# Expert tiles transposed by DMA and counted to 71, and two scalings of attention moved from VectorE to ScalarE

## The chip, the core and the metric

One core of a Trainium2 chip runs the whole program. The metric is device time in microseconds (us). Five engines work side by side and meet at semaphores: TensorE (PE) for matmuls, with PEld for its weight loads, VectorE (DVE), ScalarE (ACT), GpSimd (POOL), and SyncE (SP), which here only issues DMAs. A difference of less than 0.2% can't be told from no change in runs of this kernel.

## What is computed

One decoder layer over x of 64 sequences of 128 tokens with 256 features, with a context of the same shape. It has three blocks, each followed by a residual sum and a layer norm:

```python
# 1: gated linear scan
h    = exclusive_scan(sigmoid(log_decay), (x @ B_w.T) @ C_w.T)
x    = layernorm(x + sigmoid(x @ gate_w.T + gate_b) * h)
# 2: attention against the context
Sim  = (x @ w1)[:, :, None] + (ctx @ w2)[:, None, :] + (x * w3) @ ctx.T + b_sim
A    = softmax(Sim, axis=2);  hq = A @ ctx
Batt = softmax(max(Sim, axis=2), axis=1);  hc = Batt @ x
x    = layernorm(x + concat(x, hq, x * hq, x * hc) @ W_qv + b_qv)
# 3: one shared expert, and the best 2 of 8 experts for each token
x    = layernorm(x + shared(x) + sum over 2 of weight * expert(x))
# expert(x) = (silu(x @ w1) * (x @ w3)) @ w2, hidden width 512
```

## The kernel before, in words

Each engine runs a program of its own, written out in order; the Python code only writes these programs. The order is thus the order of the code, and what makes an engine wait is a semaphore.

**Attention stage (the first 615 us).** The 64 sequences are taken in 32 pairs, and `STEPS` is a software pipeline: in step i the engines do the gated scan of pair a = i, attention of pair b = i - 1, the output projection (`qv`) and second norm of pair c = i - 2, and the router of pair d = i - 3. In each odd d the ranks of four sequences are computed as well, which is extra work in every other step. In the attention of a pair, PE forms `sim_ps`, DVE the row maxima, ACT `aexp` = exp with its row sums `rsum` (L574), DVE the reciprocals `rinv` (L772) and the scaled rows, in place (L775, `anorm_s`). PE waits for `anorm_s` and transposes the rows (L1077). Further on the same is done with one row for each sequence: ACT makes `erow` and its sum `vsum` (L583), DVE `vinv` (L814) and the 2x2 matrix `vdiag`, which is the identity scaled by it (L816), and PE multiplies by it (L1091). After `erow` in ACT's program stands `x1` of pair a (L589), the first norm, which PE transposes at L989. POOL's program has in each step: four scatters of router rows to `expert_rows` in memory (L497), a part of the weights' split into two fp16 numbers (`unit_lo`, L487, in the first 27 steps), the residual sum `x1pre` (L506), the small operations of the first norm (L466 to L473), a second `unit_lo`, the second norm and a subtraction (L514).

**Tile stage (from 657 us to 1260 us).** Each token's row was scattered into the region of its expert, in two halves of fp16 (hi and lo: 4 blocks of 128 columns), with two words behind them, its number and its best expert. A region is read in tiles of TR = 256 rows, `NT` tiles in all: 64 for the 16384 rows, and room for the rows that don't fill a tile. `tile_row` and `tile_e` hold where a tile starts and whose weights it takes; a tile past the last one needed is computed too, and its rows go to places that nothing reads. `tiles_loop` writes a ring of `TU` = 4 steps: some steps are written out, the rest is a loop of 4 steps. Step t on PE is: 8 transposes of tile t into `txT_ps` (L1176), the second projection of tile t - 1 (`up`, L1125, 24 matmuls), the down projection of tile t - 2 (L1189, 24 matmuls), the first projection of tile t (`up`, 24 matmuls). ACT copies `txT_ps` into `txT` (L647) for the projections, DVE makes the destinations' flags from the two words (L916, L919), and POOL adds them (L524) and scatters the results (L529). SP loads tile t when tile t - 2 has been transposed and its destinations are made (L439 to L441); before the stage, PE computes the shared expert for `FILL` = 4 pairs.

**Last stage (from 1260 us).** PE computes the shared expert for the 28 pairs left, and the other engines gather, sum and norm.

## Time and profile before

| | us |
|---|---|
| median of 3 runs (1511.24 to 1514.04) | 1513.52 |
| the profiled execution, whole | 1512.1 |
| its span, first to last instruction | 1510.3 |
| PE busy in it | 1408.6 (93%) |
| DVE busy | 868.5 (58%) |
| ACT busy | 688.9 (46%) |
| POOL busy | 612.0 (41%) |

The mean granted TensorE clock is 0.977 of full speed. All times of rows are positions or durations in the profiled execution. Rows of the timeline show start, duration, engine, line, operation, output and input, count, and in brackets how long the engine was idle before and who released it. Neighbouring matmuls overlap in the rows, since they are pipelined: what a group costs PE is the distance from its start to the next group's start. The page of the profile lists the shares of engines over the whole span; the stages differ, so the windows below are read one by one.

### The profile page before, as it was taken

To read this page: it belongs to the slowest core of one execution; us is meant where nothing else is said; L and a number is where in the kernel's file an instruction comes from. 1 tells how busy PE (TensorE), PEld (TensorE's weight loads), DVE (VectorE), ACT (ScalarE), POOL (GpSimd) and SP (SyncE) were. 2 spreads that over 40 slices of the span, in tenths; PEclk is the share of its full clock that TensorE was granted. 3 is DMA by queue.
4 is the path that set the end of the run, shared out by engine and by line. 5 is a ranking of instruction groups with operands and counts; after the bars stand their busy time and mean duration, and the time that the engine had idled before them with its cause. 6 is when DMAs were issued, how large, how long until landed. Compare 5 with 4: busy or idle time off the path is not lost.

```text
span 1510.3 us, 34539 instructions
## 1 busy us (share of the span) xinstructions
PE 1408.6 (93%) x11590; PEld 1211.9 (80%) x11591; DVE 868.5 (58%) x1970; ACT 688.9 (46%) x1136; POOL 612.0 (41%) x883
## 2 busy tenths in 40 slices
PE   2799999999999997789999999999999997999995
PEld 1587777777777886578888888888888886888885
DVE  3467677776777664544444444444444444776667
ACT  0466655566555543234444444444444442444443
POOL 0346666666666554302222222222222223444444
PEclk9799999999999998899999999999999999999998
DMA  7344454455544421411212121212121223555553
GB/s 201 91 135 149 149 165 150 148 156 146 165 151 131 127 95 61 134 49 58 69 56 70 56 69 56 69 57 68 56 69 57 68 84 133 169 168 164 165 175 119
DMA packets 119374, 168.35 MB, mean 111 GB/s; under 512 B 13932, under 2 KB 79090, under 8 KB 119282
## 3 DMA queue, kind: packets, MB, share of 16 engines
q1 hardware_dynamic: 97522, 122.97, 28.2%
q0 software_dynamic: 13056, 35.80, 6.1%
q10 hardware_dynamic: 8704, 8.39, 1.6%
q8 instruction: 54, 0.88, 0.3%
q14 instruction: 38, 0.31, 0.1%
HBM read 101.93 MB, written 65.18 MB: 111 GB/s over the span
## 4 chain that ended last, share of the span: by engine, by line
PE 58%; POOL 22%; issue 14%; DMA 2%; DVE 2%; SPq 1%; ACT 1%; POOLq 0%; DVEq 0%
PE ps L1125 35%; PE ps L1189 13%; POOL expert_rows L497 8%; PE ps L1143 5%; POOL wall L487 3%; POOL nrm L469 3%; POOL area L514 2%; POOL area L506 2%; PE ps L1176 2%; POOL nrm L473 1%; POOL nrm L466 1%; POOL nrm L471 1%; PE ps L1018 1%; DMA area<-in_wunits 1%; PE ps L1024 0%
## 5 line engine op out<-in xcount | busy, mean ns | idle before, releaser
L1125 PE MATMUL ps<-area,wall 128*128 128x256 f16 x4992 | 578.1, 274 | 12.6 <-DVE area L887 7.0
L1125 PEld LDWEIGHTS ps<-area,wall 128*128 (+1 forms) x4992 | 486.4, 98 | 71.4 <-issue 11.6
L1189 PE MATMUL ps<-wall,area 128*128 x1728 | 200.5, 273 | 3.3 <-DVE area L929 1.1
L932 DVE SCALAR_TENSOR_TENSOR area<-area,ps 128x1024 f32<-128x1024 f32 x72 | 87.9, 1221 | 200.2 <-ACT area L659 200.1
L1189 PEld LDWEIGHTS ps<-wall,area 128*128 128x128 f16 x1728 | 167.5, 98 | 27.4 <-issue 8.2
L524 POOL TENSOR_TENSOR dest<-second,area 128x2 uint32<-128x2 uint32 x72 | 13.9, 193 | 402.4 <-ACT area L655 366.0
L529 POOL DMA_INDIRECT expert_out<-area,dest x144 | 139.9, 972 | 82.9 <-POOL dest L524 52.2
L651 ACT CAST area<-area 128x1024 f16<-128x1024 f32 x72 | 75.2, 1045 | 174.7 <-DVE area L926 174.7
L497 POOL DMA_INDIRECT expert_rows<-area,posr x128 | 126.1, 985 | 36.7 <-issue 35.7
L659 ACT ACTIVATE area<-ps 128x1024 f32<-128x1024 f32 x72 | 73.7, 1024 | 141.9 <-PE ps L1125 141.9
L929 DVE TENSOR_TENSOR area<-area 128x1024 f16<-128x1024 f32 x72 | 88.2, 1225 | 81.2 <-ACT area L651 81.2
L540 POOL TENSOR_TENSOR area<-area 128x1024 f16<-128x1024 f32 x28 | 59.6, 2128 | 118.1 <-ACT area L626 118.1
L926 DVE SCALAR_TENSOR_TENSOR area<-ps,area 128x1024 f32<-128x1024 f32 x72 | 88.1, 1224 | 28.8 <-PE ps L1125 28.8
L1143 PE MATMUL ps<-wall,area 128*128 128x256 f16 x768 | 89.1, 273 | 4.2 <-POOL area L540 3.1
L1143 PEld LDWEIGHTS ps<-wall,area 128*128 128x128 f16 x768 | 75.0, 98 | 13.4 <-POOL area L540 3.4
L775 DVE TENSOR_SCALAR area<-area,rinv 128x128 f32<-128x128 f32 x64 | 84.9, 1365 | 1.1
L487 POOL TENSOR_TENSOR wall<-area,wall 128x512 f16<-128x512 f32 x54 | 62.8, 1162 | 47.6 <-ACT wall L554 47.1
L887 DVE SCALAR_TENSOR_TENSOR area<-area,ps 128x1024 f32<-128x1024 f32 x32 | 39.0, 1220 | 69.2 <-ACT area L621 69.1
L1018 PE MATMUL ps<-area 128*128 128x256 f32 x256 | 67.8, 411 | 9.6 <-DVE area L727 9.6
L1004 PE MATMUL ps<-area 128*128 128x256 f32 x256 | 74.2, 413 | 0.0
L647 ACT COPY area<-ps 128x1024 f16<-128x1024 f16 x72 | 72.5, 1007 | 1.5 <-PE ps L1176 1.5
L761 DVE TENSOR_REDUCE nsmax<-ps 128x2 f32<-128x256 f32 x32 | 13.6, 424 | 103.4 <-PE ps L1046 103.4
(161 smaller groups left out, 2265.2 us busy)
## 6 DMA issues: line engine op xcount, KB each, us to landing
area<-expert_rows SPq DMA_DIRECT2D x72, 258.0 KB, 2.8
area<-expert_out SPq DMA_DIRECT2D x64, 256.0 KB, 4.1
area<-in_wunits SPq DMA_DIRECT2D x54, 256.0 KB, 2.9
area<-in_xT SPq DMA_DIRECT2D x32, 256.0 KB, 3.0
area<-in_x SPq DMA_DIRECT2D x32, 256.0 KB, 2.8
area<-in_cT SPq DMA_DIRECT2D x32, 256.0 KB, 3.4
area<-in_ctxt SPq DMA_DIRECT2D x32, 256.0 KB, 3.0
x_rows<-area SPq DMA_DIRECT2D x32, 256.0 KB, 2.1
```

What stands on the lines that cost most here:

```text
L487: g.tensor_tensor(wall[:, u, 1, :], stage[u % 4], wall[:, u, 0, :], ALU.subtract).then_inc(wlo_s, 1)
L497: pool.indirect_dma_start(out=xs[:, :], out_offset=bass.IndirectOffsetOnAxis(ap=posr[:, e // 2 % 2, e % 2 * 4 + n:e % 2 * 4 + n + 1], axis=0),
L529: pool.indirect_dma_start(out=ys[:, :], out_offset=bass.IndirectOffsetOnAxis(ap=dest[:, o.slot(TU), h:h + 1], axis=0), in_=two(tyb[o.slot( ...
L651: s_.copy(thT[b.slot(2)][:, 0, :], th32).then_inc(thi_s, 1)
L775: last = v.tensor_scalar(two(aexp)[:, s, :], two(aexp)[:, s, :], rinv[:, s:s + 1], None, ALU.mult)
L926: v.scalar_tensor_tensor(out=th32, in0=u_ps, scalar=WSCALE ** -2, in1=tthg, op0=ALU.mult, op1=ALU.mult).then_inc(th32_s, 1)
L929: v.tensor_tensor(thT[b.slot(2)][:, 1, :], th32, thT[b.slot(2)][:, 0, :], ALU.subtract).then_inc(tlo_s, 1)
L932: v.scalar_tensor_tensor(out=tthg, in0=tthg, scalar=1.0, in1=g_ps, op0=ALU.add, op1=ALU.mult).then_inc(thg_s, 1)
L1018: last = mm(bp_ps[:, s, :], part(xT_sb[a % 2], ch, s), gm[:, ch, D:2 * D], start=ch == 0, stop=ch == DC - 1)
L1125: last = mm(acc_ps[:, hch * TR:(hch + 1) * TR], wunit(e, w * DC + ch, pw, hch * P, (hch + 1) * P), xT[:, at:at + TR], start=ch == 0 and k ...
L1143: last = mm(two(cy_ps[q % 2])[:, s, :], chT[q % 2][:, pa, at:at + P], wdown(SH, hch, pw), start=hch == 0 and k == 0, stop=hch == HC - 1 an ...
L1189: last = mm(ty_ps[:, h, :], thT[c.slot(2)][:, pa, at:at + P], wdown(ec, hch, pw), start=hch == 0 and k == 0, stop=hch == HC - 1 and k == 2)
```

## The change

- `NT` is 71 instead of 72. As 71 is not a multiple of 4, `tiles_loop` writes out the last three tiles behind the loop, which then has 16 turns instead of 17.
- A tile is no longer loaded as rows and transposed by PE. SP issues for each tile one DMA for the two words behind each row (`tmeta`, 8 bytes for each of 256 rows), and four DMAs with `transpose=True`, each of which brings 256 rows by 128 columns of fp16 into a quarter of `txT`. PE's transposes, the `txT_ps` bank and ACT's copy go. `tmeta` and `txT` have four buffers, where `trow` and `txT` had two, and a tile may be loaded from the time when the second projection of the tile four before it is done.
- The softmax rows are scaled by `rinv` on ACT, in two activations behind the exponentials, instead of on DVE.
- `vdiag` is made by ACT behind `erow`, instead of by DVE.

```diff
@@ -26,7 +26,7 @@
 TR = 2 * P
-NT = NSEQ * L * TOPK // TR + E
+NT = NSEQ * L * TOPK // TR + E - 1
 REGION = NSEQ * L + TR
...
@@ -225,8 +224,8 @@
         r = Arena(area, f.at, AREA)
-        trow = [r.take(2 * XW).rearrange("p (h n) -> p h n", h=2) for _ in range(2)]
-        txT = [r.take(W2).bitcast(F16) for _ in range(2)]
+        tmeta = [r.take(4).rearrange("p (h n) -> p h n", h=2) for _ in range(4)]
+        txT = [r.take(W2).bitcast(F16) for _ in range(4)]
         tthg = r.take(2 * H)
...
@@ -301,7 +300,7 @@
                     step(j, off)
-            for s in range(NT, NT + depth):
+            for s in range(NT // TU * TU, NT + depth):
                 step(s // TU, s % TU)
@@ -436,10 +435,14 @@
                 row = sp.value_load(tile_row[0:1, bass.ds(t.n, 1)], min_val=0, max_val=ROWS - TR)
-                wait(sp, tT_mm, t.n - 1)
-                wait(sp, dest_s, t.n - 1)
-                sp.dma_start(trow[t.slot(2)], xs[bass.ds(row, TR), :].rearrange("(h p) d -> p h d", h=2)) \
-                    .then_inc(t_in[t.slot(2)], 16)
+                wait(sp, dest_s, t.n - 3)
+                sp.dma_start(tmeta[t.slot(4)], xs[bass.ds(row, TR), D:D + 2].rearrange("(h p) d -> p h d", h=2)) \
+                    .then_inc(t_in[t.slot(4)], 16)
+                wait(sp, tu_mm, t.n - 3)
+                for k in range(2 * DC):
+                    sp.dma_start(txT[t.slot(4)][:, k * TR:(k + 1) * TR],
+                                 xs[bass.ds(row, TR), k * P // 2:(k + 1) * P // 2].bitcast(F16), transpose=True) \
+                        .then_inc(t_in[t.slot(4)], 16)
             tiles_loop(sp, tiles, TU, 0)
@@ -447,7 +450,7 @@
             for i in range(2):
-                sp.wait_ge(t_out[i], 32 * (NT // 2))
+                sp.wait_ge(t_out[i], 32 * ((NT + 1 - i) // 2))
             for q in range(3):
@@ -522,7 +525,7 @@
                     g.tensor_tensor(dest[:, t.slot(TU), :], second[:, t.slot(2), :],
-                                    trow[t.slot(2)][:, :, D].bitcast(U32), ALU.add).then_inc(dest_s, 1)
+                                    tmeta[t.slot(4)][:, :, 0].bitcast(U32), ALU.add).then_inc(dest_s, 1)
                 if o.real:
@@ -574,6 +577,10 @@
                     last.then_inc(aexp_s, 1)
+                    act.wait_ge(rinv_s, b + 1)
+                    for s in range(2):
+                        last = s_.activation(two(aexp)[:, s, :], two(aexp)[:, s, :], ACT.Copy, scale=rinv[:, s:s + 1])
+                    last.then_inc(anorm_s, 1)
                 if real(b):
@@ -582,6 +589,8 @@
                                   accum_out=vsum[:, 0:1]).then_inc(verow_s, 1)
+                    act.wait_ge(vinv_s, b + 1)
+                    s_.activation(vdiag[:, :], ident[0:2, 0:2], ACT.Copy, scale=vinv[:, 0:1]).then_inc(vdiag_s, 1)
                 if real(a):
@@ -641,10 +650,6 @@
                 t, b, c = (Tile(j, off - k) for k in range(3))
-                if t.real:
-                    act.wait_ge(tT_mm, t.n + 1)
-                    wait(act, tu_mm, t.n - 1)
-                    s_.copy(txT[t.slot(2)], txT_ps).then_inc(tT_s, 1)
                 if b.real:
@@ -770,10 +775,6 @@
                     v.reciprocal(rinv[:, :], rsum[:, :]).then_inc(rinv_s, 1)
-                    dve.wait_ge(rinv_s, b + 1)
-                    for s in range(2):
-                        last = v.tensor_scalar(two(aexp)[:, s, :], two(aexp)[:, s, :], rinv[:, s:s + 1], None, ALU.mult)
-                    last.then_inc(anorm_s, 1)
                 if real(a):
@@ -812,8 +813,6 @@
                     v.reciprocal(vinv[:, :], vsum[:, :]).then_inc(vinv_s, 1)
-                    dve.wait_ge(vinv_s, b + 1)
-                    v.tensor_scalar(vdiag[:, :], ident[0:2, 0:2], vinv[:, 0:1], None, ALU.mult).then_inc(vdiag_s, 1)
                 if real(c):
@@ -910,13 +909,13 @@
                 if t.real:
-                    dve.wait_ge(t_in[t.slot(2)], t.turn(2) * 16 + 16)
+                    dve.wait_ge(t_in[t.slot(4)], t.turn(4) * 80 + 80)
                     wait(dve, dest_s, t.n - 1)
                     wait(dve, second_s, t.n)
-                    v.tensor_scalar(padno[:, :], trow[t.slot(2)][:, :, D + 1], float(E),
+                    v.tensor_scalar(padno[:, :], tmeta[t.slot(4)][:, :, 1], float(E),
                                     tile_f[:, bass.ds(t.n, 1)], ALU.is_ge, ALU.mult).then_inc(padno_s, 1)
                     dve.wait_ge(padno_s, t.n + 1)
-                    v.scalar_tensor_tensor(out=second[:, t.slot(2), :], in0=trow[t.slot(2)][:, :, D + 1],
+                    v.scalar_tensor_tensor(out=second[:, t.slot(2), :], in0=tmeta[t.slot(4)][:, :, 1],
                                            scalar=tile_f[:, bass.ds(t.n, 1)], in1=padno[:, :],
@@ -1168,16 +1167,9 @@
                     loaded[off] = first_unit(t)
-                    pe.wait_ge(t_in[t.slot(2)], t.turn(2) * 16 + 16)
-                    wait(pe, tT_s, t.n)
-                    for h in range(2):
-                        row = trow[t.slot(2)][:, h, 0:D].bitcast(F16)
-                        for k in range(2 * DC):
-                            last = tr(txT_ps[:, k * TR + h * P:k * TR + (h + 1) * P], row[:, k * P:(k + 1) * P], ident_h[:, :])
-                    last.then_inc(tT_mm, 1)
                 if b.real:
                     wait(pe, th32_s, b.n)
-                    up(u_ps, loaded[off - 1] if off >= 1 and t.real else first_unit(b), 1, txT[b.slot(2)]).then_inc(tu_mm, 1)
+                    up(u_ps, loaded[off - 1] if off >= 1 and t.real else first_unit(b), 1, txT[b.slot(4)]).then_inc(tu_mm, 1)
                 if c.real:
@@ -1190,9 +1182,9 @@
                 if t.real:
-                    pe.wait_ge(tT_s, t.n + 1)
+                    pe.wait_ge(t_in[t.slot(4)], t.turn(4) * 80 + 80)
                     wait(pe, thg_s, t.n)
-                    up(g_ps, loaded[off], 0, txT[t.slot(2)]).then_inc(tg_mm, 1)
+                    up(g_ps, loaded[off], 0, txT[t.slot(4)]).then_inc(tg_mm, 1)
             tiles_loop(pe, tiles, TU, 2)

             pe.wait_ge(thg_s, NT)
```

SP's program inside the loop of tiles, one step, before; `expert_rows` is the memory that holds the scattered rows, `area` the buffers:

```order
L438 TENSOR_LOAD tile_row
L438 ISA x2
L288 REGISTER_ALU
L441 ISA [waits dest_s,tT_mm]
L441 DMA area<-expert_rows 128x2x258
```

and after:

```order
L437 TENSOR_LOAD tile_row
L437 ISA x2
L287 REGISTER_ALU
L439 ISA [waits dest_s]
L439 DMA area<-expert_rows 128x2x2
L443 ISA [waits tu_mm]
L443 DMA_TRANSPOSE area<-expert_rows 128x256
```

The last two rows come four times in each step, the later three without the wait. One DMA of rows became one of words and four that transpose, and the wait for PE's transposes became one for the second projection.

PE's program at the start of a turn of the loop of tiles, before:

```order
L1165 TENSOR_LOAD tile_e
L1165 ISA x2
L1171 ISA
L1176 MATMUL ps<-ident_h,area 128x128 [waits tT_s,t_in0]
L1176 MATMUL ps<-ident_h,area 128x128 x7
L288 REGISTER_ALU
L1165 ISA [waits th32_s]
L1165 TENSOR_LOAD tile_e
L1165 ISA x2
L1125 ISA
L1125 MATMUL ps<-area,wall 128x256 x2
```

and after:

```order
L1164 TENSOR_LOAD tile_e
L1164 ISA x2
L287 REGISTER_ALU
L1164 ISA [waits th32_s]
L1164 TENSOR_LOAD tile_e
L1164 ISA x2
L1124 ISA
L1124 MATMUL ps<-area,wall 128x256 x2
```

The eight transposes between two loads of an expert's number are gone, so the two loads now stand side by side.

ACT's program in one step of the attention stage, before:

```order
L574 ACTIVATE area,rsum<-ps,nsmax 128x128 [waits aT_mm,vcol_s]
L574 ACTIVATE area,rsum<-ps,nsmax 128x128
L580 COPY area<-ps 128x256 [waits hq_mm,aT_mm]
L583 ACTIVATE erow,vsum<-ps,nvmax 2x128 [waits pc_mm,nvmax_s]
L589 ACTIVATE area<-area,nrm 128x256 [waits hc_mm,nb1_s]
```

and after:

```order
L577 ACTIVATE area,rsum<-ps,nsmax 128x128 [waits aT_mm,vcol_s]
L577 ACTIVATE area,rsum<-ps,nsmax 128x128
L582 ACTIVATE area<-area,rinv 128x128 [waits rinv_s]
L582 ACTIVATE area<-area,rinv 128x128
L587 COPY area<-ps 128x256 [waits hq_mm,aT_mm]
L590 ACTIVATE erow,vsum<-ps,nvmax 2x128 [waits pc_mm,nvmax_s]
L593 ACTIVATE vdiag<-ident,vinv 2x2 [waits vinv_s]
L598 ACTIVATE area<-area,nrm 128x256 [waits hc_mm,nb1_s]
```

Two scalings now stand ahead of the copy of the transposed rows, and one small activation, which waits for DVE's `vinv`, stands ahead of `x1`.

## Rows read from the trace of the kernel before

**Rows 1.** Windows: us, busy PE, PEld, DVE, ACT, POOL (instructions), clock, DMA share, GB/s.
```profile
240.00:330.00 90.00, 86.95 (x579) 70.60 (x579) 64.59 (x195) 51.56 (x115) 60.90 (x84) 1.00 0.50 158
510.00:560.00 50.00, 50.00 (x339) 41.64 (x338) 33.05 (x119) 24.13 (x56) 28.05 (x42) 1.00 0.33 101
800.00:1000.00 200.00, 199.19 (x1911) 178.06 (x1910) 95.63 (x120) 85.05 (x95) 51.03 (x71) 1.00 0.20 63
```

**Rows 2.** Waits, 60 to 500 us: waiter, releaser, total, times, longest.
```profile
PE ps L1077 <- DVE area L775: 13.5, 22, 0.8
```

**Rows 3.** Timeline of PE in the attention stage.
```profile
296.78 0.44 PE L1077 MATMUL ps<-ident,area 128*128 128x128 f32 x2 [0.60 <-DVE area L775]
...
313.83 0.44 PE L1077 MATMUL ps<-ident,area 128*128 128x128 f32 x2 [0.61 <-DVE area L775]
...
319.10 0.66 PE L989 MATMUL ps<-ident,area 128*128 128x128 f32 x4
...
331.25 0.44 PE L1077 MATMUL ps<-ident,area 128*128 128x128 f32 x2 [0.61 <-DVE area L775]
...
502.82 0.38 PE L1077 MATMUL ps<-ident,area 128*128 128x128 f32 x2
507.67 0.65 PE L989 MATMUL ps<-ident,area 128*128 128x128 f32 x4
519.04 0.38 PE L1077 MATMUL ps<-ident,area 128*128 128x128 f32 x2
524.26 0.66 PE L989 MATMUL ps<-ident,area 128*128 128x128 f32 x4
```

**Rows 4.** Timeline of DVE and POOL in the same pair.
```profile
310.48 0.16 DVE L772 RECIPROCAL rinv<-rsum 128x2 f32<-128x2 f32 x1
310.67 3.10 DVE L775 TENSOR_SCALAR area<-area,rinv 128x128 f32<-128x128 f32 x2
316.89 0.15 DVE L814 RECIPROCAL vinv<-vsum 2x1 f32<-2x1 f32 x1 [0.52 <-ACT erow L583]
312.22 1.27 POOL L506 TENSOR_TENSOR area<-area 128x512 f32<-128x512 f32 x1
329.64 1.27 POOL L506 TENSOR_TENSOR area<-area 128x512 f32<-128x512 f32 x1
```

**Rows 5.** Timeline of ACT in the same pair; below, the first activation of the program.
```profile
309.98 0.36 ACT L574 ACTIVATE area<-ps,nsmax 128x128 f32<-128x128 f32 x1
316.67 0.19 ACT L583 ACTIVATION_READ_ACCUMULATOR erow<-ps,nvmax 2x1 f32 x1
316.76 1.07 ACT L589 ACTIVATE area<-area,nrm 128x256 f32<-128x256 f32 x2
...
L546 ACT ACTIVATE decay<-decay x1: 204/204/204, 6.2 to 6.2; 128x2 f32<-128x2 f32 x1
```

**Rows 6.** PE in the tile stage; below, its sequencer's loads of experts' numbers, in ns.
```profile
656.98 0.62 PE L1176 MATMUL ps<-ident_h,area 128*128 128x128 f16 x8 [1.63 <-ACT area L631]
658.79 2.79 PE L1125 MATMUL ps<-area,wall 128*128 128x256 f16 x24 [1.19 <-ACT area L647]
...
910.26 0.61 PE L1176 MATMUL ps<-ident_h,area 128*128 128x128 f16 x8
910.71 2.78 PE L1125 MATMUL ps<-area,wall 128*128 128x256 f16 x24
...
L1165 PEldq TENSOR_LOAD <-tile_e x126: 296/298/492, 656.1 to 1257.3; - x126
```

**Rows 7.** The loads of tiles: SP's issue in ns (min/median/max), and time to landing.
```profile
L441 SPq DMA_DIRECT2D area<-expert_rows x72: 377/378/408, 643.7 to 1236.2; - x72
...
DMA to landing us min/median/max: 2.6/2.8/3.2
```

**Rows 8.** SP's DMA queue, 800 to 1000 us: packets, MB, share of 16 engines.
```profile
q1 hardware_dynamic: 6528, 6.34, 12.0%
```

More of the change, by code:

```diff
@@ L105, in build @@
         apow_ps, gm_ps = bank(6)[:, 0:D], [bank(7)[:, 0:D], bank(5)[:, 0:D]]
-        txT_ps = bank(0).bitcast(F16)
         g_ps, u_ps = bank(1, 2), bank(3, 2)
@@ L250, in build @@
         spare_out, pad_out = sems("spare_out pad_out")
-        t_in = [sem(f"t_in{i}") for i in range(2)]
+        t_in = [sem(f"t_in{i}") for i in range(4)]
         t_out = [sem(f"t_out{i}") for i in range(2)]
@@ L274, in build @@
         cnti_s, table, table_s, wexp_s, wt_s, gw_s = sems("cnti_s table table_s wexp_s wt_s gw_s")
-        tT_mm, tT_s, tg_mm, tu_mm, tth_s, thg_s, th32_s, thi_s, tlo_s, ty_mm, ty_s, padno_s, second_s, dest_s = sems(
-            "tT_mm tT_s tg_mm tu_mm tth_s thg_s th32_s thi_s tlo_s ty_mm ty_s padno_s second_s dest_s")
+        tg_mm, tu_mm, tth_s, thg_s, th32_s, thi_s, tlo_s, ty_mm, ty_s, padno_s, second_s, dest_s = sems(
+            "tg_mm tu_mm tth_s thg_s th32_s thi_s tlo_s ty_mm ty_s padno_s second_s dest_s")
         cg_mm, cu_mm, cyp_mm, cth_s, cthg_s, ch32_s, chi_s, clo_s, ysh_s = sems(
```

## Prediction

> **What bounds the kernel now.** I read the windows first, since the three stages differ. In the tile stage PE is busy 199.2 of 200 us at full clock, while DVE is busy 96, ACT 85 and POOL 51 [rows 1]. PE there issues 1911 instructions in 200 us; a tile has 80 (8 transposes and 3 times 24 matmuls), so a tile takes 200 / (1911 / 80) = 8.37 us. Whatever leaves PE's program there is time saved, unless something else comes to need more than PE. In the attention stage PE is busy 87 of 90 us [rows 1], and the waits name one thing that stops it in 22 pairs: L1077, the transposes of the softmax rows, waits for DVE's scaling L775, 0.61 us at a time [rows 2]. The timeline shows why DVE is late: the reciprocal starts at 310.48, the two scalings at 310.67, and these take 3.10 us; they end just as POOL's L506 ends, at 312.22 + 1.27 = 313.49 [rows 4]. So the scaling is held up while POOL works, and PE with it.
>
> **Attention, the scaling of the rows.** DVE loses the 3.10 us; ACT gains two activations of 128 columns from SBUF. The nearest row is the exponential over the same 128 columns, 0.36 us [rows 5]; with the reciprocal done at 310.64 the scaled rows are there at about 310.7 + 0.7 = 311.4, against a start of L1077 at 313.83. Behind the exponentials ACT had nothing to do until PE had transposed the scaled rows, so nothing is queued behind the new activations that could have run earlier. Even at three times that price they are done before PE comes. The stall goes. Its size in distances: L1077 to L1077 is 17.05 and 17.42 us in turn, mean (331.25 - 296.78) / 2 = 17.24; in the part without the stall it is 16.22, and for the step with the ranks I read L989 to L989, 16.59 [rows 3]. PE alone would thus need 16.41 a pair, 0.83 less.
>
> The Trainium skill, "ScalarE: Activation LUTs", Rules for kernel authors, tells one to multiply on VectorE and not on ScalarE. By that rule the move would cost; the rows of this trace have 1.55 us for a scaling on DVE here and 0.36 for an activation of that width on ACT, so here the row decides against it.
>
> **What is late next.** POOL. Its chain from the transposes of `x1` to the next `x1` is: L989 at 319.10, then ACT's second norm, POOL's subtraction, four scatters, a `unit_lo`, and L506, which ends at 329.64 + 1.27 = 330.91, 11.8 us later; from the end of L506 to `x1` done is 316.76 + 1.07 - 313.49 = 4.3 us [rows 3 to 5]. With 0.1 for semaphores the round takes 16.25 us, and nothing in it waits for L1077. It had 1 us of room in a period of 17.24 and has 0.2 in one of 16.41. Now `vdiag` is put into it: ACT's `erow` is done at 316.86 and `x1` started at once; now ACT waits for `vinv`, which ends at 316.89 + 0.15 = 317.04, and runs a small activation, 0.20 us by the first activation of the program, at most 0.36 [rows 4, 5]. So `x1` starts about 0.6 us later, and the round of the step with ranks becomes 16.9; in the other step the row maxima come 0.7 us earlier on DVE, and it is some 16.3. The mean is (16.9 + 16.3) / 2 = 16.6, and what the pair gains 17.24 - 16.6 = 0.64. Bounds: 0.83, if the round is hidden, and 0, if it takes all of it (or 0.2 below, were the small activation three times as long). Over 22 pairs I take 0.64 x 22 = 14, and 1 us for the first pair, whose scaling is slow too: 15 us, range 0 to 19. In the last pairs, without stall, nothing changes.
>
> **One tile less.** A tile takes 8.37 us before and 8.37 - 0.45 after (next part): 7.9 us. The tile left out is one that is computed for nobody, at the end of the row of tiles, so it is taken off the path in full. That 16 turns and three steps written out take the place of 17 turns costs nothing that the rows show.
>
> **Transposes off PE.** From L1176 to L1125 is 910.71 - 910.26 = 0.45 us for the eight transposes [rows 6], 72 times: 32.0 us. The first tile also waits for ACT's copy: 658.79 - 656.98 - 0.45 = 1.4 us [rows 6], which goes. Against this, PE's sequencer loads an expert's number in 0.30 us [rows 6], and at the start of a turn two loads now stand side by side with no transposes between them. At most the 0.45 us of cover is missing, 17 times 0.45 = 7.6 us; but the sequencer ran ahead of PE before, and taking the transposes off it saves it time as well. I take 1 us. ACT's copy (1 us a tile) and DVE's program get shorter or stay, and with 85 to 96 us busy in 200 they have room at 7.93 us a tile. POOL's scatters are untouched. This part: 32.0 + 1.4 - 1 = 32.4 us, if the tiles arrive in time.
>
> **Do they?** The load of tile t may begin when the second projection of tile t - 4 is done, which is early in step t - 3, and is needed by the first projection at the end of step t: about 7.9 x 3 - 2.6 + 5.2 = 26 us of room. Latency is hidden: a whole tile of rows landed in 2.8 us [rows 7]. What matters is the rate: the five DMAs of a tile must take less than 7.93 us of the engines together, or PE waits for the rest in each tile. The trace has no transposing DMA. From below: the rows' 258 KB took 0.120 x 200 / 24 = 1.0 us of all 16 engines [rows 8]. By pieces: 6528 packets took 0.120 x 16 x 200 = 384 us of engine time, 59 ns each, mostly of 1 KB [rows 8]. Four quarters of 256 rows are 1024 pieces of 256 bytes, and the words 256 of 8 bytes; if a small piece costs no more than a large one, that is 1280 x 59 / 16 = 4.7 us a tile. From above: each transposing DMA lands only when the one before has, at 2.8 us each as a tile does now, with the words' 2.8 us in the same row: 14 us. I take 4.7, as it is worked out from the same reads on the same queue, and it is hidden. SP's issues are 0.38 us each [rows 7], 1.9 for five, hidden too.
>
> The Trainium skill speaks against it in one place: "VectorE: DVE Perf Modes", The three transpose paths, has 1309 ns for 128x128 in bf16 by the DMA crossbar against 390 ns on TensorE. If these added up, 8 blocks would be 10.5 us a tile, and the result 1458 + 71 x (10.5 - 7.93) = 1640 us. "DMA: Bandwidth & Descriptors", Latency and other measured facts, has 261 GB/s for one kernel's transposes, which would be 1.0 us a tile, hidden. No row here shows either.
>
> **The sum.** 15 + 7.9 + 32.4 = 55.3 us. On the profiled execution, 1512.1 - 55.3 = 1456.8; the median of the runs is 1.4 us above it, so 1458 us, 3.7% less.
>
> **Rivals.**
> (a) The transposing DMAs become the bound of the tile stage, and the kernel is slower. The place is the wait of PE for `t_in` ahead of the first projection; the price is 71 x (X - 7.93), with X the time of a tile's DMAs. The 55.3 us are used up at X = 7.93 + 55.3 / 71 = 8.7 us. With four transposes one after another at 2.8 us and the words beside them, X = 11.2 and the time is 1458 + 232 = 1690 us; the upper end, 14, gives 1889. For it: the trace has no such DMA, and a transpose writes each piece over 128 partitions. Against: 2.8 us is a latency from issue to landing, and up to four tiles are in flight; the engines are busy 20% of the time there [rows 1].
> (b) The same with X between 7.93 and 8.7, say 8.3: 1458 + 26 = 1484 us. Faster still.
> (c) The attention part gives nothing, since POOL's round with `vdiag` in it is as long as the old period: 1473 us. For it: the round has 0.2 us of room. Against: DVE has 3 us less to do in each pair, and the wait itself was of PE for DVE.
> (d) The transposes were hidden on PE anyway, so only the tile and the attention count: 1458 + 32 = 1490 us. Against: PE starts each group 0.45 us later with them [rows 6], and is busy all the time.
>
> **Chances.** Forecast, all hidden, 1448 to 1466: 0.66. (a) 0.18. (b) 0.05. (c) 0.08. (d) 0.02; 0.01 is left for no change. Within the forecast the attention part moves the time by -4 to +8 and the loads by up to +6. The range starts at 1447; upward it takes in (c), (b) and (d) and ends at 1496, and leaves out (a). Faster by more than 0.2%, about what can be told from no change: 0.66 + 0.05 + 0.08 + 0.02 = 0.81. Within: 0.01. Slower: 0.18.
>
> **What would show it.** Right: the first projection of a tile follows the down projection at once, tile after tile at 7.9 us, PE busy all through, and no wait for a DMA from `expert_rows`; L1077's successor waits for nobody; pairs at about 16.6 us; and PE waits a little at L989 or L1091 in steps with ranks. Wrong: a wait of PE in each tile for the transposed quarters (rival a or b), with the DMA share of the tile stage near 1 or the landing time far above 10 us; pairs still at 17.2 us (c).

## The result, and the profile after

The changed kernel takes 1455.67 us (median of 4 runs, 1453.78 to 1456.81) against 1513.39 us of the kernel before in runs beside it: a ratio of 0.962, with a 95% interval of 0.9603 to 0.9636. The forecast was 1458 us, the range 1447 to 1496. The profiled execution took 1455.16 us with a span of 1453.2, against 1512.1 and 1510.3 before; the mean granted clock is nearly the same, 0.973 against 0.977.

The windows of the kernel after, to be read beside [rows 1] (same columns: length, busy time of PE, PEld, DVE, ACT and POOL with instructions, clock, DMA share, GB/s):

```profile
240.00:330.00 90.00, 90.00 (x610) 74.79 (x608) 46.20 (x182) 61.62 (x140) 62.17 (x88) 1.00 0.50 156
800.00:1000.00 200.00, 198.83 (x1805) 175.04 (x1803) 100.03 (x127) 66.63 (x75) 53.33 (x75) 1.00 0.27 66
```

In the attention stage PE is now busy for the whole 90 us, DVE 18 us less and ACT 10 more. In the tile stage a tile has 72 instructions on PE, so it takes 200 / (1805 / 72) = 7.98 us, against the 7.93 that the forecast used. ACT lost its copies of the transposed rows. The clock is 1.00 in both windows, which is the level of 2.4 GHz, as before, so the gain is work that left PE and waits that went, not a faster clock.

PE's timeline in the tile stage after (start, length, engine, line, operation, and in brackets the idle time and what ended it), across the end of one turn of four tiles:

```profile
856.05 2.79 PE L1181 MATMUL ps<-wall,area 128*128 x24 [0.19 <-issue]
858.67 5.40 PE L1124 MATMUL ps<-area,wall 128*128 128x256 f16 x48
863.91 2.78 PE L1181 MATMUL ps<-wall,area 128*128 x24
...
882.25 5.58 PE L1124 MATMUL ps<-area,wall 128*128 128x256 f16 x48
888.02 2.79 PE L1181 MATMUL ps<-wall,area 128*128 x24 [0.19 <-issue]
```

Nothing stands between the groups of matmuls. L1181 to L1181 is 7.86 us inside a turn, and a whole turn is 888.02 - 856.05 = 31.97 us, so the start of a turn costs 31.97 - 4 x 7.86 = 0.53 us. The same reading before, from four starts of the down projection L1189 (the first and the last are a turn apart, the two between them two tiles):

```profile
854.86 2.79 PE L1189 MATMUL ps<-wall,area 128*128 x24
863.17 2.78 PE L1189 MATMUL ps<-wall,area 128*128 x24
...
879.78 2.78 PE L1189 MATMUL ps<-wall,area 128*128 x24
888.40 2.79 PE L1189 MATMUL ps<-wall,area 128*128 x24
```

A tile inside a turn takes (879.78 - 863.17) / 2 = 8.305 us there, a turn 888.40 - 854.86 = 33.54, so the start of a turn cost 33.54 - 4 x 8.305 = 0.32 us.

All that PE waits for between 645 and 1200 us is one row (waiter, what released it, total, times, longest):

```profile
PE ps L1181 <- issue: 3.3, 16, 0.3
```

No wait for a DMA from `expert_rows` is there. The 57.1 us that the span lost fall into three places. From the start to the first matmul of the tile stage it is 656.98 - 637.00 = 20.0 us; 1.2 of these lie ahead of the first L989, where the diff changes nothing that I can name; in the profiled executions of all the kernels here that point lies anywhere between 43.8 and 46.0 us, so the 1.2 is no effect of the change that could be told from chance. The tile stage itself, from there to the first matmul of the last stage, went from 607.2 to 569.5 us, 37.7 less. The last stage grew by 0.5.

Now the DMAs of the tile stage after, from 800 to 1000 us: the queue (packets, MB, share of 16 engines), to be read beside [rows 8], and SP's timeline of its issues.

```profile
q1 hardware_dynamic: 35600, 6.62, 18.3%
```

```profile
800.25 4.98 SPq L443 DMA_TRANSPOSE area<-expert_rows  x4
806.16 0.39 SPq L439 DMA_DIRECT2D area<-expert_rows  x1
808.11 4.98 SPq L443 DMA_TRANSPOSE area<-expert_rows  x4
```

The queue moved 5.5 times as many packets for nearly the same bytes, and its share only rose from 12.0% to 18.3%. That is 0.183 x 16 x 200 = 586 us of engine time for 35600 packets, 16.5 ns each (186 bytes each on average). With 25.07 tiles in the window, which is 1420 packets for each, a tile's DMAs take 586 / 16 / 25.07 = 1.46 us of all 16 engines. SP issues four transposes in 4.98 us, though, 1.14 us for each DMA by the medians, where a plain one took 0.38 [rows 7]. So the five DMAs of a tile keep SP for 4.98 + 0.39 = 5.4 us of its 7.86. SP has its own loads of registers besides, and what is left over shows as its wait for the second projection (700 to 1200 us: in total, times, longest):

```profile
SPq L443 <- PE ps L1124: 87.2, 57, 1.7
```

That is 87.2 us in some 62.6 tiles, so SP has about 1.4 us of room in a tile. It is the next bound of this stage, and it is nearer than the DMA engines.

Last, DVE, ACT and POOL in one pair of the attention stage after, to be read beside [rows 4] and [rows 5]:

```profile
299.28 0.16 DVE L777 RECIPROCAL rinv<-rsum 128x2 f32<-128x2 f32 x1
299.47 0.69 ACT L582 ACTIVATE area<-area,rinv 128x128 f32<-128x128 f32 x2 [0.24 <-DVE rinv L777]
301.02 1.27 POOL L509 TENSOR_TENSOR area<-area 128x512 f32<-128x512 f32 x1
305.71 0.29 ACT L593 ACTIVATE vdiag<-ident,vinv 2x2 f32<-2x2 f32 x1 [0.22 <-DVE vinv L815]
305.92 1.07 ACT L598 ACTIVATE area<-area,nrm 128x256 f32<-128x256 f32 x2
```

The scaled rows are done at 299.47 + 0.69 = 300.16, before POOL begins its L509 at 301.02; PE takes them at 301.86 without a wait. L1076 stands at 285.63, 301.86 and 318.55, so a pair takes 16.46 us, against 17.24 before [rows 3]. One by one, the step without ranks went from 17.05 to 16.22 us and the step with them from 17.42 to 16.69; PE waits for nobody between 60 and 500 us.

### The profile page after: what moved, and what is told of

The parts are those of the page before. It is cut to its first block, busy times and chain, and to the rows that moved or that the text cites. A ratio compares the mean times of both kernels' runs of the same rounds, so it can differ in the third digit from the quotient of the medians.

```text
span 1453.2 us, 33376 instructions
## 1 busy us (share of the span) xinstructions
PE 1368.7 (94%) x10942; PEld 1172.5 (81%) x10943; DVE 758.8 (52%) x1869; ACT 647.5 (45%) x1157; POOL 609.8 (42%) x880
## 4 chain that ended last, share of the span: by engine, by line
PE 58%; POOL 23%; issue 14%; DVE 2%; DMA 2%; SPq 1%; ACT 1%; POOLq 0%; DVEq 0%; ACTq 0%
PE ps L1124 36%; PE ps L1181 13%; POOL expert_rows L500 8%; PE ps L1142 5%; POOL wall L490 4%; POOL nrm L472 3%; POOL area L517 3%; POOL area L509 2%; POOL nrm L474 1%; POOL nrm L476 1%; POOL nrm L469 1%; PE ps L1017 1%; PE ps L1023 0%; DMA area<-in_wunits 0%; SPq L365 0%
## 5 line engine op out<-in xcount | busy, mean ns | idle before, releaser
L1124 PE MATMUL ps<-area,wall 128*128 128x256 f16 x4944 | 564.1, 274 | 12.8 <-DVE area L886 7.3
L1124 PEld LDWEIGHTS ps<-area,wall 128*128 (+1 forms) x4944 | 483.3, 98 | 77.8 <-issue 16.9
L1181 PE MATMUL ps<-wall,area 128*128 x1704 | 197.8, 273 | 4.4 <-issue 3.3
L1181 PEld LDWEIGHTS ps<-wall,area 128*128 128x128 f16 x1704 | 165.2, 98 | 28.2 <-issue 9.1
L750 DVE BATCH_NORM_STATS2 bn<-area 128x6 f32<-128x256 f32 x128 | 48.2, 418 | 82.7 <-POOL area L509 81.5
L472 POOL TENSOR_TENSOR nrm<-nrm,mhalf 128x2 f32<-128x2 f32 x96 | 67.4, 702 | 7.6 <-POOL nrm L469 0.2
```

The costliest lines, as they stand in the source:

```text
L472: g.tensor_tensor(nrm[:, 1, :], nrm[:, 0, :], mhalf[:, :], ALU.pow).then_inc(rs_s, 1)
L1124: last = mm(acc_ps[:, hch * TR:(hch + 1) * TR], wunit(e, w * DC + ch, pw, hch * P, (hch + 1) * P), xT[:, at:at + TR], start=ch == 0 and k ...
L1181: last = mm(ty_ps[:, h, :], thT[c.slot(2)][:, pa, at:at + P], wdown(ec, hch, pw), start=hch == 0 and k == 0, stop=hch == HC - 1 and k == 2)
```

## The experiments

Each was timed beside the kernel before on one chip. "Gain" is against the 1512.0 to 1512.5 us of it there.

**Parts of the change.**

`nt71`, the kernel before with 71 tiles and nothing else:

```diff
-NT = NSEQ * L * TOPK // TR + E
+NT = NSEQ * L * TOPK // TR + E - 1
```

> The kernel before with 71 tiles and nothing else. If the tile left out is on PE's path in full, it saves one step of the tile stage, 8.4 us: 1505 us. If the step at the end lay beside other work, or if the three steps written out behind the loop cost as much as the tile gives, it saves 0 to 4 us: 1509 to 1513 us.

It took 1503.45 us, ratio 0.994 (0.9925 to 0.9956): a gain of 9.1 us, where one tile of 8.37 was expected. The left-out tile is gone from the path in full: in the traces the tile stage takes 599.1 us in place of 607.2.

`act_only`, the kernel before with both scalings on ACT:

```diff
+  act.wait_ge(rinv_s, b + 1)
+  ... two activations (Copy, scale=rinv) on aexp, then anorm_s
+  act.wait_ge(vinv_s, b + 1)
+  s_.activation(vdiag[:, :], ident[0:2, 0:2], ACT.Copy, scale=vinv[:, 0:1])
-  ... the same products on DVE
```

> The kernel before with both scalings of attention on ScalarE and nothing else. By the traces of before and after, from the second pair on L1077 comes 17.5 us earlier in all at the end of attention, with 1.4 us at the first pair: 1513.4 - 18 = 1495 us. If a part of what the two traces differ by ahead of the tile stage comes from the other edits (the program's length, the loads at the start), the gain is nearer to the predicted 15 or below: 1498 to 1503 us.

It took 1496.58 us, 0.9895 (0.988 to 0.991): a gain of 16 us, and PE has no wait left between 60 and 500 us. Its steps take the same 16.22 and 16.69 us as after.

`dma_only`, the kernel after with 72 tiles and both scalings back on DVE:

> The tiles transposed by DMA, with 72 tiles and both scalings on VectorE as before. If the parts add up, the tile stage is 607.2 us long before and 569.5 + 8.0 here: 30 us less, 1484 us. A step of three of four should be 7.86 us and the fourth longer by 0.5 us, with PE waiting for its own sequencer at L1181's place. If the DMAs were late now and then and the gain were smaller than PE's 0.445 us times 72, the time is 1488 to 1500 us.

It took 1483.55 us, 0.9805 (0.979 to 0.982): a gain of 29 us, with the old stall still there. PE's waits from 60 to 500 us:

```profile
PE ps L1076 <- DVE area L774: 13.7, 22, 0.8
```

The three parts give 9 + 16 + 29 = 54 us against 57 together. They don't stand in each other's way, and what they leave over is about what the three medians can be off by. The stages in the traces agree: the tile stage lost 8.1 us in `nt71` and 29.0 in `dma_only`, 37.1 of the 37.7 together, and nothing in `act_only`.

**Which of the two scalings matters.**

`vdiag_dve`, the kernel after with only the 2x2 matrix back on DVE:

```diff
-  act.wait_ge(vinv_s, b + 1)
-  s_.activation(vdiag[:, :], ident[0:2, 0:2], ACT.Copy, scale=vinv[:, 0:1]).then_inc(vdiag_s, 1)
+  dve.wait_ge(vinv_s, b + 1)
+  v.tensor_scalar(vdiag[:, :], ident[0:2, 0:2], vinv[:, 0:1], None, ALU.mult).then_inc(vdiag_s, 1)
```

> The changed kernel with the 2x2 matrix made by VectorE again; only the softmax rows are scaled on ScalarE. In the trace of after, x1 is done at 306.99 us and PE's transposes of it start at 307.07, so POOL's round with ScalarE's vdiag in it (16.6 and 16.3 us) is just as long as PE's period. If that round sets the period, taking 0.3 us out of it leaves PE alone, 16.22 and 16.59 us: 1 to 2 us less over 23 pairs, 1454 us. If PE sets it, no change: 1455.7 us. If VectorE's instruction is held up by POOL as the scaling of the rows was, and that comes onto the path, 1 to 3 us more.

It went the other way: 1472.07 us (1471.59 to 1473.97), 0.9734 (0.9721 to 0.9747), 16.4 us slower than the kernel after. PE no longer waits for the softmax rows, but has a new wait in half of the pairs:

```profile
PE ps L1031 <- POOL area L517: 6.3, 11, 0.6
```

The wait is of the steps without ranks: these take 17.46 us, the others 16.94. L1031 transposes the rows whose low half POOL makes in L517. Followed back in the timeline of that kernel (DVE, POOL, ACT, PE, in order of time):

```profile
298.13 1.16 POOL L490 TENSOR_TENSOR wall<-area,wall 128x512 f16<-128x512 f32 x1
298.18 1.13 DVE L815 TENSOR_SCALAR vdiag<-ident,vinv 2x2 f32<-2x2 f32 x1
299.23 0.74 DVE L748 BATCH_NORM_STATS2 bn<-ps 128x6 f32<-128x256 f32 x2
300.22 0.68 DVE L841 TENSOR_TENSOR area<-area 128x512 f32<-128x512 f32 x1
300.34 0.61 POOL L469 TENSOR_TENSOR nrm<-mv,eps 128x2 f32<-128x2 f32 x1 [1.04 <-DVE mv L752]
302.26 0.32 POOL L476 TENSOR_TENSOR nrm<-zero,nrm 128x2 f32<-128x2 f32 x1
302.61 1.02 ACT L612 ACTIVATE area<-ps,nrm 128x256 f32<-128x256 f32 x2 [1.42 <-POOL nrm L476]
304.36 1.16 POOL L517 TENSOR_TENSOR area<-area 128x512 f16<-128x512 f32 x1 [1.78 <-ACT area L617]
305.57 0.62 PE L1031 MATMUL ps<-ident_h,area 128*128 128x128 f16 x8 [0.60 <-POOL area L517]
```

A product of four numbers lasts 1.13 us on DVE: it starts 0.05 us behind POOL's `unit_lo` and ends at 299.31, when `unit_lo` ends (299.29). In the steps with ranks it starts later in `unit_lo` and lasts 0.38, but again until 0.02 us past its end (316.38 + 0.38, against 315.59 + 1.15). The statistics for the second norm stand behind it on DVE, so POOL's norm begins at 300.34. There its first small operation takes 0.61 us where it takes 0.19 or 0.20 alone, because DVE's L841 has begun in the meantime. In the same step of the kernel after the second norm begins 4.09 us after `x1pre` ended and lasts 1.51; here it is 4.85 and 2.24, which is 1.49 more. In the step with ranks it is 0.14 more. The distances of L509 agree: 17.46 and 16.94 us here, 16.11 and 16.81 after, (1.35 + 0.13) / 2 = 0.74 per pair and 16.3 us in 22 pairs.

`dve_tt`, the kernel after with the softmax rows on DVE as one tensor-tensor product, `vdiag` on ACT:

```diff
+  v.tensor_tensor(two(aexp), two(aexp), rinv[:, :].unsqueeze(2).to_broadcast([P, 2, P]), ALU.mult)
```

> The changed kernel with the softmax rows scaled on VectorE again, but as one tensor-by-tensor product with the reciprocals repeated along the row, instead of two products with a scalar for each partition. If what cost the time was that this form of instruction waits for POOL (3.10 us for two of them beside POOL's L487 and L506), the other form takes 0.3 to 0.4 us here, PE does not stall, and the time is that of after: 1455 us. If VectorE as such was too late or any of its instructions is held up while POOL works, L1076 stalls again by 0.6 us a pair: 1470 to 1473 us.

It took 1475.26 us, 0.9749 (0.973 to 0.9767). The product in its timeline, with POOL's two operations:

```profile
310.50 3.11 DVE L775 TENSOR_TENSOR area<-area,rinv 128x256 f32<-128x256 f32 x1
310.94 1.17 POOL L490 TENSOR_TENSOR wall<-area,wall 128x512 f16<-128x512 f32 x1
312.05 1.27 POOL L509 TENSOR_TENSOR area<-area 128x512 f32<-128x512 f32 x1
```

3.11 us, as with the two scalar products [rows 4], and its end is 0.29 us after POOL's. So whether the product takes a scalar for each partition or a second tensor does not matter here. Where the product stands against POOL tells more. Over the whole kernel before, one product of L775 takes 0.28 us in the median. The first of the two in the pair of [rows 4], read by itself, and POOL's scatter beside it:

```profile
310.12 0.96 POOL L497 DMA_INDIRECT expert_rows<-area,posr  x1 [0.30 <-issue]
310.67 2.91 DVE L775 TENSOR_SCALAR area<-area,rinv 128x128 f32<-128x128 f32 x1
```

It begins inside the last of the four scatters, and 0.44 us before `unit_lo` (311.11), so it would be over by then. So the scatter holds it too, and it does not get in between the scatter, `unit_lo` and `x1pre`, which follow each other within 0.03 us.

PE's steps in the traces take, without ranks and with them:

| softmax rows, `vdiag` | kernel | us |
|---|---|---|
| DVE, DVE | before | 17.05, 17.42 |
| DVE, ACT | `dve_tt` | 17.05, 17.42 |
| ACT, DVE | `vdiag_dve` | 17.46, 16.94 |
| ACT, ACT | after | 16.22, 16.69 |

A pair of `dve_tt` is thus no shorter than before, one of `vdiag_dve` by 0.04 us, and with both on ACT it is 0.78 shorter. The times say the same: `dma_only` less a tile of 8.1 us is 1475.4 us, from which either scaling alone on ACT gains 0 or 3 us, and both together 20 (16 in `act_only`, where nothing else was changed).

**POOL's order instead of another engine.** DVE is held up longest where `unit_lo` stands right ahead of `x1pre`. These kernels move both `unit_lo` of a step, and the second norm goes ahead of the second of them; the rest is as named.

`lo_moved`, the kernel after with this edit in POOL's program:

```diff
-  if i >= 0 and 2 * i < UNITS:
-      unit_lo(2 * i)
   ... x1pre, first norm
+  if i >= 0 and 2 * i < UNITS:
+      unit_lo(2 * i)
+  ... second norm
   if i >= 0 and 2 * i + 1 < UNITS:
       unit_lo(2 * i + 1)
-  ... second norm
   ... wait for xhi, xlo
```

> The changed kernel with POOL's two unit_lo of a step moved: the first stands behind the first norm instead of ahead of x1pre, the second between the second norm and the wait for ScalarE's cast, where POOL was idle for 1.8 us. It shortens the round from POOL's subtraction to the next one by 1.2 us. In after that round and PE are about level (pairs of 16.6 us, PE alone 16.4), so some 0.2 us x 23 = 4 to 5 us go: 1451 us. If PE alone sets the period in after already, no change: 1455.7 us.

It took 1452.36 us (1450.81 to 1455.64), 0.9604 (0.9591 to 0.9617): 3 us less than after by the medians, with intervals that overlap. The trace shows 1.1 us of it: the steps with ranks take 16.59 us in place of 16.69, 11 times. That is PE's own pace, which it also has at the end of the stage before [rows 3], so in the changed kernel POOL's order costs 0.1 us in every other step and no more.

`vdiag_lo`, the same edit in `vdiag_dve`:

> The 2x2 matrix on VectorE (the run at 1472 us), with POOL's two unit_lo moved in the same way. If that run lost its 16 us because POOL's round had become longer than PE's period (VectorE's small product waits for POOL's unit_lo, the statistics of qv come behind it, and POOL's second norm behind these), then 1.2 us less in the round brings it back: 1452 to 1457 us. If the cost is only that the matrix comes late for PE's L1090, it stays near 1470 us.

It took 1454.25 us, 0.9619 (0.9605 to 0.9634), 18 us less than `vdiag_dve`. The steps take 16.22 and 16.59 us. The new wait was POOL's round, and moving two operations of POOL removes it.

`dve_lo`, the same edit with both scalings on DVE, as before:

> Both scalings on VectorE as in the kernel before, 71 tiles by DMA as in after, and POOL's two unit_lo moved. Nothing of the move to ScalarE is left. If VectorE was late only because its products wait until POOL's x1pre is done, and x1pre now comes 1.2 us earlier, the stall of 0.6 us at L1077's place goes too, and the time is 1453 to 1458 us, as with ScalarE. If VectorE's work as such is the cost, the time stays where the two stages' other gains leave it: 1474 us.

It took 1456.57 us, 0.9634 (0.962 to 0.9649), the same as the kernel after, and PE waits for nobody between 60 and 500 us. From its timeline:

```profile
301.03 2.15 DVE L775 TENSOR_SCALAR area<-area,rinv 128x128 f32<-128x128 f32 x2
301.62 1.27 POOL L507 TENSOR_TENSOR area<-area 128x512 f32<-128x512 f32 x1
303.41 0.38 PE L1077 MATMUL ps<-ident,area 128*128 128x128 f32 x2
```

The product ends at 303.18, again 0.29 us after POOL's operation (302.89), but only `x1pre` now stands between the scatters and that end, without `unit_lo` ahead of it, and PE comes at 303.41. The product is still held for 2.15 us; it is done 0.23 us before PE wants it. A pair takes 16.40 us. So the move to ACT was one cure of two: the stall came from what POOL had in its order beside the product, not from how much DVE had to do.

**How near the tile stage is to its next bound.**

`halves`, the kernel after with eight transposing DMAs of 128 rows per tile in place of four of 256:

```diff
-  for k in range(2 * DC):
+  for h in range(2):
+      at = row + h * P if h else row
+      for k in range(2 * DC):
```

> The changed kernel with each transposing DMA cut into two of 128 rows, eight for a tile, with the same bytes and pieces. SP's issue of one over 256 rows takes 1.14 us, 4.98 us for the four. If an issue costs what its rows cost, the eight take some 5 to 6 us and the time stays at 1456 us. If it costs the same for each DMA whatever its size, the eight take 9.1 us and with words and loads SP needs some 10 us for a tile: SP becomes the bound, 71 x (10 - 8.0) = 140 us more, 1600 us. If the 16 DMA engines mattered, nothing would change, as they do the same work.

It took 1717.23 us, 1.1351 (1.1326 to 1.1376). Each issue still takes SP 1107 to 1164 ns, half of them over 1141, at half the rows. SP's timeline, and PE's wait (650 to 1100 us):

```profile
803.06 0.39 SPq L439 DMA_DIRECT2D area<-expert_rows  x1
803.59 10.03 SPq L445 DMA_TRANSPOSE area<-expert_rows  x8
814.92 0.39 SPq L439 DMA_DIRECT2D area<-expert_rows  x1
```

```profile
PE ps L1126 <- DMA area<-expert_rows: 97.5, 38, 4.1
```

A tile takes 814.92 - 803.06 = 11.9 us: 10.03 for the issues, 0.39 for the words, the rest SP's own loads of registers: between 700 and 1200 us the profile names no wait of SP for another engine, where it has the one of 87.2 us after. It was said that the bound would be the issues; their size was taken too low (1600 us said). DMA time is not what grew: the queue's share in this kernel is 12.8%, lower than after.

`ring2`, the kernel after with two buffers `txT` in place of four, so that SP waits for the second projection of tile t - 2 in place of t - 4:

```diff
-  wait(sp, tu_mm, t.n - 3)
+  wait(sp, tu_mm, t.n - 1)
```

> The changed kernel with two buffers for the transposed tile in place of four, so that the load of tile t may start when the second projection of tile t - 2 is done, 10.5 us before PE wants it. SP's issues take 5 us, and the last quarter lands some 2 to 3 us behind its issue: 8 us, so it should fit, 1456 to 1460 us. If the transposed quarters land later than that, PE waits in every tile: each microsecond of lateness is 71 us, 1500 us and more.

It took 1458.15 us (2 runs), 0.9639 (0.9617 to 0.966), with no wait of PE for the rows. The time from issue to landing fits into far less room than the four buffers give it. The 2.5 us more are not of the tile stage, which takes 569.2 us in the trace against 569.5 after.

`tu8`, eight tiles in a turn of the loop in place of four (`TU = 8`):

> The changed kernel with eight tiles in a turn of the loop in place of four, so 7 turns in place of 16, and more steps written out. In the trace of after a turn has one place where PE waits for its sequencer, after the loads of three experts' numbers: a turn is 31.97 us against 4 x 7.86 = 31.44, 0.5 us more. If that comes once in a turn, 9 of them go: 4.8 us less, 1451 us. If the gap belongs to the loads as such or the longer program costs fetches of its own, 1454 to 1457 us.

It took 1452.33 us (1452.13 to 1455.06), 0.960 (0.9586 to 0.9614). PE's waits from 645 to 1200 us are less than half of those after:

```profile
PE ps L1181 <- issue: 1.4, 7, 0.3
```

The interval of the time touches that of the kernel after, but the tile stage settles it: from its first matmul to the first of the last stage it takes 1207.19 - 642.44 = 564.8 us against 569.5, which is 4.7 less. The 9 or so turns that are left out are 9 x 0.53 = 4.8 us. In the profiled execution the attention stage took back 5.4 us, and not through its steps, which are 16.22 and 16.69 us as after: they lie at the first and the last pair, whose lengths differ by 1 us and more between kernels that are the same there (the first distance is 17.80 us before and 19.19 in `dma_only`).

`lo_tu8`, `lo_moved` and `tu8` together:

> The changed kernel with the unit_lo moved and with eight tiles in a turn. The two act in different stages, so their gains add: 4 to 5 us in attention and 3 us in the tile stage, 1448 us. If the eight tiles gave nothing (their interval touches that of after), 1451 us as with the unit_lo alone.

It took 1450.35 us (1449.12 to 1451.54), 0.9593 (0.958 to 0.9606), the lowest of all; its interval and that of the kernel after overlap by 0.0003. Its tile stage takes 564.8 us again and its steps in attention 16.22 and 16.59, so both gains are there in the trace, 4.7 and 1.1 us.

## Why the prediction was right, and where it was not

**Tile stage, the steps.** That PE sets this stage, that the eight transposes leave it in full, and that one tile less is one tile saved, all came as worked out: the period fell from 8.305 to 7.86 us inside a turn, 0.445 x 72 = 32.0 us, and the tile gave 8 (9.1 when taken out alone). The rival that the transposes were hidden on PE anyway falls with `dma_only`.

**The start of a turn.** I put 1 us for the loads that now stand side by side. A turn's start costs 0.53 us against 0.32, over some 17 turns 3.5 us, of which 1 was in the sum. This is why the stage gained 37.7 and not the 40.3 of the working. I reasoned that PE's sequencer saves time too; it did not save enough.

**Do the tiles arrive in time?** Yes, but two terms were mis-sized, on opposite sides. The price of a packet was carried over from packets of 1 KB: 59 ns said, 16.5 measured, with 1420 packets a tile where 1280 were counted, so 1.46 us a tile and not 4.7. And SP's issue was carried over from a plain DMA: 0.38 us said, 1.14 measured, so 5.4 us a tile for five DMAs and not 1.9. Both are hidden in 7.86 us, so the time came out right; but the margin that counts is that of SP, about 1.4 us a tile, and the prediction looked for it at the DMA engines. That the real bound left room as well was luck, since its term was too small by a factor of nearly three. `halves` shows the bound: double the issues, and the kernel is 13.5% slower while the queue's engines are less busy. The rival (a) had the right price, 71 times what X exceeds 7.93, with an X that did not come: with the X of `halves`, some 830 us of stage over 71 tiles or 11.7, it gives 1458 + 268 = 1726 us, and 1717 was measured. The rule of the Trainium skill that I set against the change ("VectorE: DVE Perf Modes", The three transpose paths, 1309 ns for a 128x128 block) is not a rate of this kernel, where each DMA takes two such blocks: here eight of them and the words took 1.46 us of the engines, and 5.4 us of SP. In `halves`, where each block is a DMA of its own, eight take 10.03 us of SP, close to the 10.5 that I had worked out from that figure. For the time of the DMA engines the other figure of the Trainium skill, 261 GB/s or 1.0 us a tile ("DMA: Bandwidth & Descriptors", Latency and other measured facts), is nearer.

**Attention, first step.** DVE's scaling was late because POOL worked beside it, as I read it, and on ACT it is not late: two activations of 0.384 to 0.40 us, where 0.36 was taken. The stall went in all 22 pairs.

**Attention, what is late next.** Here a step failed, though the size came out close: a gain of 0.78 us a pair against 0.64 said, within the bound of 0.83. I said that `vdiag` on ACT makes `x1` start about 0.6 us later, and that POOL's round then takes 16.9 us in the steps with ranks and sets the pace, 16.6 in the mean. The delay is 0.36 us: from the end of `x1pre` to the start of `x1` it is 3.63 us, against 3.27 before. The steps with ranks take 16.69 us and not 16.9, 0.1 more than PE alone, and the small waits of PE at L989 or L1091 that I gave as a sign did not come. And I did not look at what `vdiag` had done on DVE. There, in the kernel before, it was held up by `unit_lo` just as the softmax rows were by POOL, with the statistics of the second norm queued behind it:

```profile
299.24 1.16 POOL L487 TENSOR_TENSOR wall<-area,wall 128x512 f16<-128x512 f32 x1
299.28 1.13 DVE L816 TENSOR_SCALAR vdiag<-ident,vinv 2x2 f32<-2x2 f32 x1
300.36 0.76 DVE L745 BATCH_NORM_STATS2 bn<-ps 128x6 f32<-128x256 f32 x2
```

Taking it away gives back more than ACT's delay costs, so the sign of that term was wrong: left on DVE it makes a period of 17.20 us, on ACT 16.46. `vdiag_dve` and `vdiag_lo` show it from both sides. What I had was the right rule, that the end of one wait is the start of the next, with only one of the two edits run through it.

The Trainium skill has the mechanism: "SBUF — State Buffer", SBUF: two separate sides, says that VectorE and GpSimd share one pair of ports under an exclusive lock, so that one blocks the other for a whole instruction, where VectorE's operation is in a two-port mode or has two inputs in SBUF (the latter only against an operation of GpSimd that reads SBUF). These traces agree in both directions: three products on DVE end 0.28 or 0.29 us after POOL's operation does (3.10, 3.11 and 2.15 us long), and POOL's small operations last 0.61 and 0.68 us beside a product of 128x512 on DVE. That the hold is this lock, and whether the form counts beyond these two, no run here shows.

**The sum.** 15 + 7.9 + 32.4 = 55.3 us was said and 57.1 of span measured: attention 18.8 with the first pair, against 15; the tile stage 37.7, against 40.3; 1.2 at the program's start that no term foresaw; and 0.5 lost in the last stage. Attention was too low, the tile stage too high, and that these two nearly cancel is luck.

## What to carry to other kernels

When an elementwise operation on DVE takes several times its own length, look at what POOL runs in that moment: moving two operations in POOL's order did here what moving two operations to ACT did, and the smallest operation on DVE mattered as much as the largest, because of what was queued behind it. For each edit that moves an operation, run through both what it delays on the new engine and what it frees on the old one. Before DMAs take over work, count the issues on their queue as well as the bytes and packets; here, where an issue cost the same for 128 rows as for 256, few large ones were better.

## What was not expected of the hardware

- A transposing DMA occupies SP for 1.14 us, for 256 rows as for 128; a plain one for 0.38.
- The packets of the transposing DMAs and the words, 186 bytes each on average, cost 16.5 ns of an engine each, where packets of mostly 1 KB in the same place cost 59.
- A product of 2x2 numbers on DVE took 1.13 or 0.38 us, as it began early or late in POOL's operation, and ended with it both times; on ACT it takes 0.29.
- A product on DVE of 0.28 us that begins in a scatter of POOL did not get in before two operations of POOL behind it: 3.10 us.
- Two loads of numbers at a turn's start cost PE 0.53 us in place of 0.32, though its sequencer had less to issue.
